# Softmax reciprocals turned through a buffer in memory instead of by a transpose on TensorE

**Profile.** How to read it: one execution, slowest core, us unless ns; L and a number is a source line. 1 busy time by engine, 2 the same in 40 slices (tenths; PEclk the granted TensorE clock), 3 DMA queues, 4 the chain that set the end, 5 groups by cost and what they waited for, 6 DMA issues and landing times.

```text
span 1216.0 us, 29969 instructions
## 1 busy us (share of the span) xinstructions
PE 1172.0 (96%) x10706; PEld 1010.5 (83%) x10706; DVE 922.1 (76%) x2607; ACT 774.2 (64%) x1764; POOL 331.7 (27%) x906
## 2 busy tenths in 40 slices
PE   6779999999999999999999999999999999999987
PEld 5668888888888888888888888888888888888765
DVE  3547778787777878788787877878777787877776
ACT  3136667667576666666666666766757666666665
POOL 4103132231323223132231413223141322312131
PEclk8889999999999999999999999999999999999989
DMA  6093955919376490946729295591938649093760
GB/s 212 1 163 46 177 85 71 184 31 184 55 145 113 62 189 26 189 64 102 155 47 187 38 179 79 76 182 33 186 49 158 99 65 189 23 140 62 111 99 18
DMA packets 91585, 129.99 MB, mean 107 GB/s; under 512 B 7336, under 2 KB 42288, under 8 KB 91440
## 3 DMA queue, kind: packets, MB, share of 16 engines
q1 hardware_dynamic: 91440, 128.09, 59.2%
HBM read 44.18 MB, written 8.39 MB: 43 GB/s over the span
## 4 chain that ended last, share of the span: by engine, by line
PE 89%; DVE 3%; DMA 3%; ACT 2%; issue 1%; SPq 1%; POOL 0%; POOLq 0%; DVEq 0%; ACTq 0%
PE job L403 43%; PE turn L525 17%; PE ctx_ps L550 10%; PE score L508 9%; PE ctx_ps L578 4%; PE ctx_ps L561 3%; PE job L447 2%; DMA q_stack<-q_l 1%; DVE hids_l L845 1%; PE job L480 1%; ACT y L638 1%; DMA out<-out_sb 1%; DVE hids_h L843 1%; SPq L338 1%; DMA x_in<-in_x 1%
## 5 line engine op out<-in xcount | busy, mean ns | idle before, releaser
L626 ACT ACTIVATE probs<-probs,shift 128x512 f32<-128x512 f32 x512 | 365.8, 717 | 66.0 <-POOL shift L954 65.8
L724 DVE CUSTOM_DVE_ANT_0 probs<-score,mask 128x512 f32<-128x512 f32 x512 | 332.4, 687 | 85.7 <-PE score L508 82.8
L954 POOL TENSOR_SCALAR shift<-rowmax 128x1 f32<-128x1 f32 x512 | 109.6, 214 | 710.6 <-DVE rowmax L724 709.3
L525 PE MATMUL turn<-ident,probs 128*128 128x128 f32 x2048 | 280.6, 274 | 8.4 <-ACT probsT L614 7.4
L525 PEld LDWEIGHTS turn<-ident,probs 128*128 128x128 f32 x2048 | 239.2, 141 | 38.4 <-ACT probs L626 11.0
L614 ACT ACTIVATE probsT<-turn 128x512 f32<-128x512 f32 x384 | 226.1, 589 | 64.7 <-PE turn L525 64.7
L508 PE MATMUL score<-k_stack,q_stack 128*128 128x512 f32 x512 | 185.4, 441 | 8.5 <-DMA q_stack<-q_l 6.3
L550 PE MATMUL ctx_ps<-probsT,v_use 128*32 128x128 f32 x4096 | 139.2, 277 | 0.0
L550 PEld LDWEIGHTS ctx_ps<-probsT,v_use 128*32 128x32 f32 x4096 | 104.6, 110 | 21.9 <-issue 21.8
L648 ACT ACTIVATE prod_h<-job 128x512 fp32r<-128x512 f32 x96 | 57.4, 598 | 86.6 <-PE job L403 86.6
L638 ACT ACTIVATE y<-job,b_cols 128x512 f32<-128x512 f32 x64 | 44.0, 687 | 103.6 <-PE job L403 103.6
(11 more groups left out here) (102 smaller groups left out, 2459.8 us busy)
## 6 DMA issues: line engine op xcount, KB each, us to landing
adj_in<-in_adj SPq DMA_DIRECT2D x16, 1024.0 KB, 16.2
mask<-in_adj SPq DMA_DIRECT2D x64, 256.0 KB, 8.7
k_stack<-k_h SPq DMA_DIRECT2D x64, 256.0 KB, 5.6
k_stack<-k_l SPq DMA_DIRECT2D x64, 256.0 KB, 8.1
q_stack<-q_h SPq DMA_DIRECT2D x64, 256.0 KB, 9.7
q_stack<-q_l SPq DMA_DIRECT2D x64, 256.0 KB, 10.9
x_in<-in_x SPq DMA_DIRECT2D x16, 512.0 KB, 14.7
v_use<-v_new SPq DMA_DIRECT2D x32, 256.0 KB, 12.3
```

The lines of the kernel that those rows point to most:

```text
L525: last = pe.transpose(turn_ps[k % 2][:, c * P:(c + 1) * P], probs[:, ring, c * P:(c + 1) * P], ident[:])
L626: act.activation(ring, ring, ACT.Exp, bias=shift[:, k % 8:k % 8 + 1], scale=SCORE_SCALE, accum_out=rowsum[:, step % 2, h:h + 1]).then_inc( ...
L724: dve.tensor_tensor_reduce(probs[:, soft(b, i), :], score_ps[i % 2][:], mask[:, t, :], 1.0, float(np.finfo(np.float32).min), ALU.mult, ALU ...
L954: pool.tensor_scalar(shift[:, h:h + 1], rowmax[:, h:h + 1], -SCORE_SCALE, None, ALU.mult).then_inc(shift_ready, 1)
```

**Starting point.**

| | before |
|---|---|
| time, median of 3 | 1214.74 us |
| time of the profiled execution | 1217.85 us |
| its span | 1216.0 us |
| mean granted TensorE clock | 0.987 |
| busy: TensorE, its weight loads | 1172.0 us (96%), 1010.5 us (83%) |
| busy: VectorE | 922.1 us (76%) |
| busy: ScalarE | 774.2 us (64%) |
| busy: GpSimd | 331.7 us (27%) |

**Task.**

```python
# attention: x (16, 512, 256), 8 heads of 32, mask = 2 * adj
scores = einsum('bhqd,bhkd->bhqk', q, k) * SCALE * mask[:, None]
attn = softmax(scores, axis=-1)            # over the 512 keys
ctx = einsum('bhqk,bhkd->bhqd', attn, v)
x = layernorm(x + ctx.reshape(b, s, 256) @ Wo.T + bo)
```

**Patch.** The wide copy, the transposition and the copy out of PSUM go. ScalarE issues a store that writes the reciprocals [128 rows, 4 heads] to a buffer in memory as [4, 128], waits later in the same pair until it has landed, and issues a load that reads each of the four rows of 128 values to 32 partitions. The buffer, the turned tile and their semaphores are double. VectorE waits for the load before it normalises, which now stands behind the first of its two score products. The last context matmul now signals the end of the step's product.

```diff
...
-        rinvT = sb("rinvT", [P, P])
+        rinvT = sb("rinvT", [P, 2, P])
...
         rowsum = sb("rowsum", [P, 2, GROUP])
         rinv = sb("rinv", [P, 2, GROUP])
-        rinv_wide = sb("rinv_wide", [P, P])
+
+        rinv_rows = [nc.dram_tensor(f"rinv_rows{k}", [GROUP, P], F32) for k in range(2)]
...
-        ctx_acc, rinv_ps, wo_ps = ctx_ps[:, 0:P], ctx_ps[:, P:2 * P], ctx_ps[:, 2 * P:2 * P + F]
+        ctx_acc, wo_ps = ctx_ps[:, 0:P], ctx_ps[:, 2 * P:2 * P + F]
...
         probs_ready, turned = sem("probs_ready"), sem("turned")
         copied_act, copied_dve = sem("copied_act"), sem("copied_dve")
-        rinv_raw, rinv_ready, pv_made, rinvT_ready, ctx_ready = (
-            sem("rinv_raw"), sem("rinv_ready"), sem("pv_made"), sem("rinvT_ready"), sem("ctx_ready"))
+        rinv_raw, pv_made, ctx_ready = sem("rinv_raw"), sem("pv_made"), sem("ctx_ready")
+        rinv_stored = [sem(f"rinv_stored{k}") for k in range(2)]
+        rinvT_loaded = [sem(f"rinvT_loaded{k}") for k in range(2)]
...
                 for c in range(NT):
                     for h in range(GROUP):
                         col = g * P + DH * h
-                        pe.matmul(ctx_acc[DH * h:DH * (h + 1), :], v_use[:, c, col:col + DH],
-                                  probsT[:, step % 2, h, c * P:(c + 1) * P],
-                                  start=(c == 0), stop=(c == NT - 1), tile_position=(0, DH * h))
-
-            def turn_reciprocals(b, i):
-                if (i - PV_LAG) % GROUP:
-                    return
-                graph, k = ago(b, i, PV_LAG)
-                if not exists(graph):
-                    return
-                pe.wait_ge(rinv_ready, due(graph, STEPS, k // GROUP + 1))
-                pe.transpose(rinv_ps, rinv_wide[:], ident[:]).then_inc(pv_made, 1)
+                        last = pe.matmul(ctx_acc[DH * h:DH * (h + 1), :], v_use[:, c, col:col + DH],
+                                         probsT[:, step % 2, h, c * P:(c + 1) * P],
+                                         start=(c == 0), stop=(c == NT - 1), tile_position=(0, DH * h))
+                last.then_inc(pv_made, 1)
             def out_product(b, i):
                 if (i - WO_LAG) % GROUP:
...
                     out_product(b, second)
                     turn(b, second)
                     context(b, second)
-                    turn_reciprocals(b, second)
                     scores(b, first)
                     scores(b, second)
                     for unit in units_in(b, p):
...
                 ring = probs[:, soft(graph[0] + graph[1], k), :]
                 act.activation(ring, ring, ACT.Exp, bias=shift[:, k % 8:k % 8 + 1],
                                scale=SCORE_SCALE, accum_out=rowsum[:, step % 2, h:h + 1]).then_inc(probs_ready, 1)
+
+            def store_reciprocals(b, i):
+
+                if (i - RINV_LAG - 2) % GROUP:
+                    return
+                graph, k = ago(b, i, RINV_LAG + 2)
+                if not exists(graph):
+                    return
+                step = k // GROUP
+                act.wait_ge(rinv_raw, due(graph, STEPS, step + 1))
+
+                if (n := due(graph, 16 * STEPS // 2, 16 * (step // 2))) is not None:
+                    act.wait_ge(rinvT_loaded[step % 2], n)
+                act.dma_start(rinv_rows[step % 2].ap().rearrange("h n -> n h"), rinv[:, step % 2, :],
+                              allow_slow_non_contiguous=True)\
+                    .then_inc(rinv_stored[step % 2], 16)
+
+            def load_reciprocals(b, i):
+                if (i - RINV_LAG - 2) % GROUP:
+                    return
+                graph, k = ago(b, i, RINV_LAG + 2)
+                if not exists(graph):
+                    return
+                step = k // GROUP
+                act.wait_ge(rinv_stored[step % 2], due(graph, 16 * STEPS // 2, 16 * (step // 2 + 1)))
+
+                if (n := due(graph, STEPS, step - 1)) is not None:
+                    act.wait_ge(ctx_ready, n)
+                act.dma_start(rinvT[:, step % 2, :], rinv_rows[step % 2].ap().unsqueeze(1).to_broadcast([GROUP, DH, P]))\
+                    .then_inc(rinvT_loaded[step % 2], 16)
             def job(graph, j):
                 if j in VECTOR_ONLY:
...
                     for i in (2 * p, 2 * p + 1):
                         exponentials(b, i)
                         copy_turned(b, i)
+                        if i == 2 * p:
+                            store_reciprocals(b, 2 * p + 1)
                     for i in (2 * p, 2 * p + 1):
                         if i in SPLIT_X_SLOTS:
                             split_x(b, SPLIT_X_SLOTS.index(i))
                     for graph, j in jobs_in(b, p):
                         job(graph, j)
+                    load_reciprocals(b, 2 * p + 1)
                     if (b, p) == GCN_AT:
                         act.wait_ge(gcn_loaded, 16 * 3)
                         for layer in range(3):
...
                     return
                 step = k // GROUP
                 dve.wait_ge(probs_ready, due(graph, SLOTS, GROUP * (step + 1)))
+
+                if (n := due(graph, 16 * STEPS // 2, 16 * (step // 2))) is not None:
+                    dve.wait_ge(rinv_stored[step % 2], n)
                 dve.reciprocal(rinv[:, step % 2, :], rowsum[:, step % 2, :]).then_inc(rinv_raw, 1)
-            def widen_reciprocals(b, i):
-
-                if (i - RINV_LAG) % GROUP:
-                    return
-                graph, k = ago(b, i, RINV_LAG)
-                if not exists(graph):
-                    return
-                step = k // GROUP
-                dve.wait_ge(rinv_raw, due(graph, STEPS, step + 1))
-
-                if (n := due(graph, STEPS, step)) is not None:
-                    dve.wait_ge(pv_made, n)
-                dve.tensor_copy(rinv_wide[:].rearrange("p (h d) -> p h d", h=GROUP),
-                                rinv[:, step % 2, :].unsqueeze(2).to_broadcast([P, GROUP, DH]))\
-                    .then_inc(rinv_ready, 1)
-
-            def copy_reciprocals(b, i):
+            def normalise_context(b, i):
                 if (i - CTX_LAG) % GROUP:
                     return
                 graph, k = ago(b, i, CTX_LAG)
...
                 step = k // GROUP
                 g, t = divmod(step, NT)
                 dve.wait_ge(pv_made, due(graph, STEPS, step + 1))
-                dve.tensor_copy(rinvT[:], rinv_ps).then_inc(rinvT_ready, 1)
-
-            def normalise_context(b, i):
-                if (i - CTX_LAG) % GROUP:
-                    return
-                graph, k = ago(b, i, CTX_LAG)
-                if not exists(graph):
-                    return
-                step = k // GROUP
-                g, t = divmod(step, NT)
-                dve.wait_ge(rinvT_ready, due(graph, STEPS, step + 1))
-                dve.tensor_tensor(ctxT[:, g, t, :], ctx_acc, rinvT[:], ALU.mult).then_inc(ctx_ready, 1)
+                dve.wait_ge(rinvT_loaded[step % 2], due(graph, 16 * STEPS // 2, 16 * (step // 2 + 1)))
+                dve.tensor_tensor(ctxT[:, g, t, :], ctx_acc, rinvT[:, step % 2, :], ALU.mult).then_inc(ctx_ready, 1)
             def residual2(b, i):
                 if (i - Y2_LAG) % GROUP:
...
                 if not exists(graph) or g != GROUPS - 1:
                     return
                 dve.wait_ge(wo_made, due(graph, NT, t + 1))
+
+                dve.wait_ge(pv_made, min(due(graph, STEPS, NT * g + t + 2), B * STEPS))
                 dve.wait_ge(res_ready, due(graph, NT, NT))
                 dve.tensor_tensor(y2[:, t % 2, :], wo_ps, res[:, t, :], ALU.add).then_inc(y2_ready, 1)
...
                 for p in pairs(b):
                     first, second = 2 * p, 2 * p + 1
                     outs = [(graph, j - OUT3) for graph, j in jobs_in(b, p) if OUT3 <= j < X_T]
-                    copy_reciprocals(b, second)
                     residual2(b, second)
-                    normalise_context(b, second)
                     moments2(b, second)
                     copy_turned(b, first)
                     variance2(b, second)
                     normalise2(b, second)
                     mask_scores(b, first)
+                    normalise_context(b, second)
                     mask_scores(b, second)
                     reciprocals(b, second)
-                    widen_reciprocals(b, second)
                     if p in NORM1_PAIRS:
                         normalise1((b, 1), NORM1_PAIRS.index(p))
                     for graph, t in outs:
```

**After the run.** New time over old: 1.718, so slower.

The changed kernel takes 2085.82 us (median of 4 runs, 2079.52 to 2095.6) against 1214.64 us: a ratio of 1.718, with a 95% interval of 1.712 to 1.724. The profiled execution took 2095.6 us, its span is 2093.5 us. The 871 us are 6.8 us for each of the 128 steps.

A forecast was written before the change was run, and what follows sets the result against it. The prediction took TensorE to bound the kernel; 1215 us plus 61 us for loaded steps minus 10 us for idle ones gave 1266 us. It predicted 1265 us, 8 times in 10 between 1190 and 1360 us.

The forecast's parts named there:

- That TensorE bounds the kernel, and that the transposition is on its path: TensorE, busy 96% of the span, runs in order; each of 128 steps has a 0.26 us transposition in the chain.
- the saving: On TensorE, 33 us of transposition goes, but the weight load shows: 0.1 to 0.2 us a step, 13 to 26 us.
- VectorE's two copies: VectorE loses two copies a step, which ends nothing, since it waits for others.
- The store's landing: ScalarE waits for the store: output stores land after 2.4 us, up to 11.6 us; 2.3 us of waiting in loaded stretches.
- idle stretches would gain 10 us: In 52 idle steps the wait is short and each gains 0.2 us: -10 us.
- The 4 us: Store's packets: 32 pieces on each of 16 engines at 0.126 us each, called an estimate from above.
- The load: ScalarE issues it after the store lands; VectorE waits for it one pair of slots later; no time given.
- The issue of both transfers on ScalarE: ScalarE issues the store and the load, put at 1 us of issuing a step.
- ScalarE's slack: Loaded steps: ScalarE needs 9.8 us against 9.00, 0.8 us over; about 76 such steps, +61 us.
- The direction: Whole kernel: slower 0.60, faster 0.33, within 0.3% 0.07.
- The way to the other side: Small transfers overtake large ones, the store lands in about 2.4 us everywhere, 0.15 us a step saved: 1196 us; faster 0.33.

**Why the prediction was wrong.**

The main cause of the measured outcome: the time from a transfer's issue until it is reported as landed now lies in the loops that the steps go through (a step is four heads of one tile of rows; there are 128). ScalarE waits for the store, 8.64 us in idle stretches, before it goes on to its own work and the next store: in an idle stretch a store and ScalarE's work up to the next one took 12.9 us. Beside the large copies the load is in the loop too: VectorE waits for it before it multiplies, and the next step's reciprocals, which the next store needs, stand behind that product; such a round took 25.6 us. The chain that ended last goes through the store in 118 of the 128 steps and through the load in 86. Before, a step lasted 9.5 us (1214.6 / 128); now it lasts 16.3 us on average. Without either transfer the kernel took 1208.3 us, with the load alone 1500.5 us, with the store alone 1744.7 us (one run), with both 2085.8 us: 292 us for the load, 536 us for the store, 878 us for both, so the two nearly add up. Two steps of the prediction failed: the price of the store's landing, and the load, which had none.

Point by point:

- **That TensorE bounds the kernel, and that the transposition is on its path**: right. But the saving was put at 13 to 26 us, and with both transfers taken away the kernel gained 4.7 us (1212.97 to 1208.26 us; by the interval of the ratio, 0.992 to 0.998, 2.4 to 9.9 us). Most of the transposition's time comes back in the scores behind it: with the transposition the two took 0.26 + 0.47 = 0.73 us together, without it the scores take 0.66 us, where they take 0.46 us elsewhere. That is 0.07 us a step, 9 us in all; over the whole chain the scores grew from 105 to 129 us while 33 us of transposition went. That it is the scores' weight load, which the transposition had hidden, fits the trace: without the transposition this load begins 0.20 us after the last context matmul begins, and the first score with it.
- **That VectorE's two copies end nothing**: right; the 4.7 us hold their removal too.
- **The store's landing**: the first step that failed. It was put at the median of the output stores, 2.4 us, and at 4 us of packets where the engines are full, so that idle stretches would gain 10 us and only loaded ones lose. Measured, it is 8.64 us in idle stretches and 9.27 us in those where the other queue kept the DMA engines busy. ScalarE's 2 us of work cover little of that, in any stretch. The 4 us came from a price per packet, worked out from the share of the DMA engines' time that the queue's packets took, and were called an estimate from above. For the occupation they are: the new queue's packets took 0.014 us each (0.035 * 16 * 2093.5 / 84480), not 0.126. For the landing they are none, as a packet's time does not say when its write is done. Yet this step alone does not explain the miss: with a store of 128 pieces of 16 bytes, which lands in 1.40 us in idle stretches, the kernel still took 1572.6 us, over the range.
- **Why the store is so slow**: shown by taking one thing away at a time. 512 pieces of 4 bytes side by side in 2 KB of memory: 8.64 us, or 9.46 us and 2204.7 us for the kernel with the load reading the input x. The same 512 pieces, in the same pattern, 512 bytes apart, with the load reading x as well: 1.84 us, and 1582.9 us for the kernel (one run each). 128 pieces of 16 bytes: 1.40 us and 1572.6 us. So it is neither the number of pieces nor the pattern but that 4-byte writes go to neighbouring places. The 16-byte pieces are neighbours too, in the same 2 KB, and are fast: neighbourhood alone does not do it, and whether the size of the pieces or their number in a stretch of memory counts beside it stays open. The Trainium skill, "DMA: Bandwidth & Descriptors", section "Specifications", says that below 512 bytes a DMA engine reads, modifies and writes. The runs agree at most in part: the neighbouring 4-byte pieces behave like such updates waiting for one another (that form of it is my reading, and no run shows it), while the spread ones and the 16-byte ones, all under 512 bytes too, land in 1.40 to 2.22 us in idle stretches.
- **The load**: the second step that failed. It had no price in the sum, although the waits of both engines were named. Alone it costs 292 us, which by itself leaves the range (1500.5 us). It lands in 2.5 us with the engines idle, which the schedule covers (VectorE waited for 6 of 45 such loads), and in 7.6 us (median) to 14.1 us beside the large copies of SyncE's queue, which it does not (60 of 61). The Trainium skill, "DMA: Bandwidth & Descriptors", section "Queues, rings and completion order", says that both issuing engines' queues run on the same 16 DMA engines, which take turns between them a packet at a time. The trace agrees that they share them: both small transfers slow down when the other queue is full, the 16-byte store from 1.4 to 13.6 us in the one place of nearly every graph where it meets a burst of large copies; there its first packet is recorded only 9.4 us (median) after its issue. How the turns are taken no run here shows.
- **The issue of both transfers on ScalarE**, put at 1 us a step: right, 0.36 + 0.53 = 0.89 us.
- **ScalarE's slack**: the sum compared ScalarE's busy time with the step's length, and found 0.8 us too much in loaded steps. The wait is not a term to be added to busy time once. It sits in a loop, in idle stretches through ScalarE's own order and in loaded ones through VectorE as well, and the loop's length, not an engine's load, sets the step. With the store alone, where ScalarE's order closes the loop without the load, the kernel already took 1744.7 us.
- **The direction** was right, with 0.60 on slower, but the way to it only in part: idle stretches, which were to gain, lose as well. The size was not right, 871 us where 50 were forecast, and the upper end of 1360 us was far too low. The way to the other side, small transfers that overtake the large ones and land in 2.4 us, did not come about: not even in idle stretches was the store so fast, and the 16-byte store, which was, did not overtake the large copies where it met them.

What stays open: which distance between 4-byte writes is enough, and whether it is the distance or the larger buffer that comes with it; why the packed store takes 0.8 us longer when the load reads x, and the kernel 119 us; and how the 292 us of the load divide between waiting and the lower TensorE clock that follows each long wait.

**What to carry to other kernels.**

A DMA that an engine waits for is priced by issue to landing, in the busiest stretch and on the ring of waits that it closes, not by its bytes or its share of the DMA engines: here transfers that took 3.5% of the engines made the kernel 72% slower. A transposing store of single elements into packed memory was the slowest form tried here; the same elements written in longer pieces or apart landed in a sixth to a quarter of the time where the engines were idle. And an instruction between two others on TensorE may cost far less than its own 0.26 us, as its neighbour may take longer without it: 33 us of chain gave back 5 us.

**What the runs showed of the hardware.**

- The data packets of the packed store are recorded as over 1.28 us after its issue (median of idle stretches), and its semaphore reaches its full count at 8.64 us. The spread store's packets are over as early, and it lands at 1.84 us. The records of packets say nothing of the 7 us in between. The Trainium skill, "DMA: Bandwidth & Descriptors", section "Anatomy of one DMA — SWDGE (gpsimd) path", says, for another way of issuing, that a semaphore can only be raised once the last byte is confirmed in the target memory; the gap here fits that.
- A load issued behind an unfinished store on the same queue lands about when the store does, in the median 1.8 us later: it takes 8.34 us in idle stretches, against 2.52 us without the store. Taking away the wait did not take away the delay.
- TensorE's time grows with its idleness: the same 10578 matmuls are busy for 1161.6 us with neither transfer and for 1417.0 us after the change. In the kernel with 16-byte pieces the granted clock fell to 0.50 (1.2 GHz) after TensorE had been busy for 0.21 of 5.30 us, and 32 context matmuls then took 1.87 us instead of the 1.01 us that they took at 1.00 (2.4 GHz).
